# Graph convolutions: the product of x with the root weights, computed inside the gather pass instead of the dense stage

### Which function is being tuned?

```
def _graph_conv(x, src, dst, W_rel, b, W_root):
    agg = jax.ops.segment_sum(x[src], dst, num_segments=N)
    return agg @ W_rel + b + x @ W_root
h = elu(_graph_conv(x, src, dst, W1_rel, b1, W1_root))
h = elu(_graph_conv(h, src, dst, W2_rel, b2, W2_root))
h = elu(_graph_conv(h, src, dst, W3_rel, b3, W3_root))
```

### Which lines change?

The gather passes of layer 1 get the second product. In `sum_messages_phase`, with the new argument `root`, each of the first 50 units also carries one tile of x @ W_root + b: ACT loads the tile's 128 rows of x (two alternating buffers, one of them in `k.att`), PE transposes the two halves between the two steps of the unit, ACT copies them to SBUF (into `row_stats`), PE multiplies after the unit (two matmuls of 256 columns), DVE adds the bias (kept in the 50th tile of `acc`) into the buffer in which the rows lay, and ACT stores it to a new table in DRAM, `root_dram`. One PSUM bank serves both transposes and product. Units 50 to 121 are as before.

In `graph_conv_phase` the rows of x, their transposes and their two matmuls are gone, as are ACT's copy of the sums (`place`) and the bias. PE transposes straight out of `acc`; its code is written out for all 50 tiles instead of a loop. SP loads `root_dram`'s rows, which DVE adds where it added the bias. DVE's order in the gather loop is written with `add` ahead of `begin`.

```diff
+            def root_tile(t, s, first, last):
+                act.wait_ge(root_turned, t + 1)
+                if not first:
+                    act.wait_ge(root_summed, t)
+                act.copy(xT, root_ps[:, 0:D]).then_inc(xT_made, 1)
+                if not first:
+                    act.wait_ge(root_added, t)
+                    act.dma_start(root_dram[bass.ds((t - 1) * P, P), :], (row_1, row_0)[s]).then_inc(root_stored, 16)
+                    if not last:
+                        act.wait_ge(root_stored, t * 16)
+                        act.dma_start((row_1, row_0)[s], table[bass.ds((t + 1) * P, P), :]).then_inc(loaded[1 - s], 16)
...
+            def add_root(t, s):
+                dve.wait_ge(root_summed, t + 1)
+                dve.tensor_tensor((row_0, row_1)[s], root_ps[:, D:2 * D], bias_sb, ALU.add).then_inc(root_added, 1)
...
+                with dve.Fori(0, NTP // 6) as i:
+                    for s in range(6):
+                        add(i * 2 + s // 3, s % 3)
+                        add_root(i * 6 + s, s % 2)
+                        begin(i * 2 + s // 3 + 1, s % 3)
...
+            def turn_root(t, s):
+                pe.wait_ge(loaded[s], (t - s) * 8 + 16)
+                if not before(t, 1):
+                    pe.wait_ge(root_added, t)
+                for c in range(2):
+                    ins = pe.transpose(root_ps[:, c * P:(c + 1) * P], (row_0, row_1)[s][:, c * P:(c + 1) * P], k.ident[:])
+                ins.then_inc(root_turned, 1)
+            def multiply_root(t):
+                pe.wait_ge(xT_made, t + 1)
+                for c in range(2):
+                    ins = pe.matmul(root_ps[:, D:2 * D], xT[:, c * P:(c + 1) * P], w_sb[:, c, :], start=(c == 0), stop=(c == 1))
+                ins.then_inc(root_summed, 1)
+            def root_unit(u):
+                sum_unit(u // 3, u % 3, u < 3, lambda: turn_root(u, u % 2))
+                multiply_root(u)
...
 def graph_conv_phase(...)
-            sp.dma_start(bias_sb[:], bias.partition_broadcast(P)).then_inc(w_in, 16)
-                    sp.wait_ge(turned, t - 3)
-                sp.dma_start(xin[:, s, :], table_in[bass.ds(t * P, P), :]).then_inc(loaded[s], 16)
+                    sp.wait_ge(y_summed, t - 3)
+                sp.dma_start(root[:, s, :], root_dram[bass.ds(t * P, P), :]).then_inc(loaded[s], 16)
...
-            pipeline(act, (place, 0), (take, 1), (exp, 3))
+            pipeline(act, (take, 0), (exp, 2))
...
+            def turn(t):
+                if t >= 2:
+                    pe.wait_ge(aggT_made, t - 1)
+                for c in range(2):
+                    at = t * MSGW + c * P
+                    ins = pe.transpose(t_ps[t % 2][:, c * P:(c + 1) * P], acc[:, at:at + P], k.ident[:])
+                ins.then_inc(turned, 1)
+            def multiply(t):
+                pe.wait_ge(aggT_made, t + 1)
+                if t >= 2:
+                    pe.wait_ge(y_summed, t - 1)
+                for c in range(2):
+                    ins = pe.matmul(y_ps[t % 2][:, 0:D], aggT[:, t % 2, c * P:(c + 1) * P], w_sb[:, c, :],
+                                    start=(c == 0), stop=(c == 1))
+                ins.then_inc(summed, 1)
+            turn(0)
+            turn(1)
+            pe.wait_ge(w_in, 32)
+            for t in range(NTP):
+                multiply(t)
+                if t + 2 < NTP:
+                    turn(t + 2)
...
+                dve.wait_ge(loaded[s], (t - s) * 4 + 16)
...
-                dve.tensor_tensor(y[:, b, :], y_ps[b][:, 0:D], bias_sb[:], ALU.add).then_inc(y_summed, 1)
+                dve.tensor_tensor(y[:, b, :], y_ps[b][:, 0:D], root[:, s, :], ALU.add).then_inc(y_summed, 1)
```

More of the change, by code:

```diff
@@ L1347, in sum_messages_phase @@
         step_summed, step_added = m.sem("step_summed"), m.sem("step_added")
+        if root is not None:
+            w_root, bias, root_dram, row_stats = root
+            w_sb = m.sb("w_root", [P, 2, D])
+            row_0, row_1 = k.att[:, 0:D], m.sb("row_1", [P, D])[:]
+            xT = row_stats[:].rearrange("p t n -> p (t n)")[:, 0:D]
+            root_ps = m.ps("root_ps", [P, BANK])
+            bias_sb = acc[:, NT * MSGW:NT * MSGW + D]
+            w_in, bias_in, acc_cleared, root_stored = (m.sem(n) for n in ("w_in", "bias_in", "acc_cleared", "root_stored"))
+            loaded = [m.sem(f"loaded{s}") for s in range(2)]
+            root_turned, xT_made, root_summed, root_added = (
+                m.sem(n) for n in ("root_turned", "xT_made", "root_summed", "root_added"))
         block = ctx.enter_context(nc.Block())
@@ L1408, in weigh @@
                 ins.then_inc(ready, 1)
+            def root_tile(t, s, first, last):
[9 more added lines that the diff above has]
+                        act.dma_start((row_1, row_0)[s], table[bass.ds((t + 1) * P, P), :]).then_inc(loaded[1 - s], 16)
+            if root is not None:
+                for s in range(2):
+                    act.dma_start((row_0, row_1)[s], table[s * P:(s + 1) * P, :]).then_inc(loaded[s], 16)
+                for c in range(2):
+                    act.dma_start(w_sb[:, c, :], w_root[c * P:(c + 1) * P, :]).then_inc(w_in, 16)
+                act.wait_ge(acc_cleared, 1)
+                act.dma_start(bias_sb, bias.partition_broadcast(P)).then_inc(bias_in, 16)
+                root_tile(0, 0, True, False)
+                root_tile(1, 1, False, False)
+                with act.Fori(1, NTP // 2 - 1) as i:
+                    for s in range(2):
+                        root_tile(i * 2 + s, s, False, False)
+                root_tile(NTP - 2, 0, False, False)
+                root_tile(NTP - 1, 1, False, True)
+                act.wait_ge(root_added, NTP)
+                act.dma_start(root_dram[(NTP - 1) * P:NTP * P, :], row_1).then_inc(root_stored, 16)
+                act.wait_ge(root_stored, NTP * 16)
             if weighted:
@@ L1445, in _, with sum_unit @@
                 begin(0, s)
+            def add_root(t, s):
+                dve.wait_ge(root_summed, t + 1)
+                dve.tensor_tensor((row_0, row_1)[s], root_ps[:, D:2 * D], bias_sb, ALU.add).then_inc(root_added, 1)
             dve.memset(acc, 0.0).then_inc(step_added, 1)
             begin(0, 2)
-            add(0, 0)
-            with dve.Fori(0, units // 3 - 1) as i:
+            done = 0
+            if root is not None:
+                dve.wait_ge(step_added, 1)
+                dve.sem_inc(acc_cleared, 1)
+                dve.wait_ge(bias_in, 16)
+                with dve.Fori(0, NTP // 6) as i:
[3 more added lines that the diff above has]
+                        begin(i * 2 + s // 3 + 1, s % 3)
+                for u in range(NTP // 6 * 6, -(-NTP // 6) * 6):
+                    add(u // 3, u % 3)
+                    if u < NTP:
+                        add_root(u, u % 2)
+                    begin(u // 3 + 1, u % 3)
+                done = -(-NTP // 6) * 2
+            with dve.Fori(done, units // 3 - 1) as i:
                 for s in range(3):
+                    add(i, s)
                     begin(i + 1, s)
[L1452 to L1456, removed]
+            for u in range(units // 3 * 3 - 3, units):
+                add(u // 3, u % 3)
+                if u + 3 < units:
+                    begin(u // 3 + 1, u % 3)
         @block.tensor
         def _(pe):
-            def sum_unit(i, s, first):
+            def sum_unit(i, s, first, between=None):
                 u = i * 3 + s
@@ L1474, in sum_unit @@
                     ins.then_inc(step_summed, 1)
-            for s in range(3):
-                sum_unit(0, s, True)
-            with pe.Fori(1, units // 3) as i:
+                    if r == 0 and between is not None:
+                        between()
+            def turn_root(t, s):
[13 more added lines that the diff above has]
+                multiply_root(u)
+            done = 1
+            if root is None:
+                for s in range(3):
+                    sum_unit(0, s, True)
+            else:
+                pe.wait_ge(w_in, 32)
+                for u in range(6):
+                    root_unit(u)
+                with pe.Fori(1, NTP // 6) as i:
+                    for s in range(6):
+                        sum_unit(i * 2 + s // 3, s % 3, False, lambda: turn_root(i * 6 + s, s % 2))
+                        multiply_root(i * 6 + s)
+                for u in range(NTP // 6 * 6, -(-NTP // 6) * 6):
+                    if u < NTP:
+                        root_unit(u)
+                    else:
+                        sum_unit(u // 3, u % 3, False)
+                done = -(-NTP // 6) * 2
+            with pe.Fori(done, units // 3) as i:
                 for s in range(3):
```

50 lines of the change are left out of this document (14 added, 36 removed).

### Where does the old version spend its time?

How to read it: one execution, slowest core, us unless ns; L and a number is a source line. 1 busy time by engine, 2 the same in 40 slices (tenths; PEclk the granted TensorE clock), 3 DMA queues, 4 the chain that set the end, 5 groups by cost and what they waited for, 6 DMA issues and landing times. The chain is left out here.

```text
span 8689.6 us, 83703 instructions
## 1 busy us (share of the span) xinstructions
PE 4965.4 (57%) x17588; PEld 3832.1 (44%) x17589; DVE 3885.4 (45%) x6919; ACT 961.3 (11%) x2513; POOL 5495.9 (63%) x5860
## 2 busy tenths in 40 slices
PE   0355556455553666685566756666556667355554
PEld 0244445344442444564445644455444554344443
DVE  2466666566667222242222332223522226466666
ACT  0000001100003000030000200001333333100003
POOL 2477772777760777747777567775477770577770
PEclk6677777777776778887778877788777888677776
DMA  2344442444433333333333333333333332544442
GB/s 97 115 119 117 119 117 60 135 117 118 117 102 104 105 105 105 105 106 103 105 105 105 107 103 105 105 105 104 120 105 105 105 105 85 166 119 119 120 118 66
DMA packets 450814, 943.04 MB, mean 109 GB/s; under 512 B 116468, under 2 KB 254328, under 8 KB 449919
## 3 DMA queue, kind: packets, MB, share of 16 engines
q0 software_dynamic: 277216, 753.12, 31.3%
q1 hardware_dynamic: 164315, 186.83, 6.9%
q10 hardware_dynamic: 9072, 1.04, 0.1%
HBM read 868.92 MB, written 78.05 MB: 109 GB/s over the span
## 5 line engine op out<-in xcount | busy, mean ns | idle before, releaser
L1359 POOL DMA_INDIRECT l1aa_messages<-table,l1aa_index x784 | 741.2, 945 | 465.7 <-issue 238.5
L1359 POOL DMA_INDIRECT l2a_messages<-table,l2a_index x784 | 741.2, 945 | 277.9 <-issue 238.5
L1359 POOL DMA_INDIRECT l1ca_messages<-table,l1ca_index x784 | 741.2, 945 | 248.4 <-issue 238.5
L1359 POOL DMA_INDIRECT l1ba_messages<-table,l1ba_index x784 | 741.2, 945 | 248.4 <-issue 238.5
L997 POOL DMA_INDIRECT l3a_messages<-table_h,l3a_index x782 | 744.0, 951 | 238.8 <-issue 235.8
L997 POOL DMA_INDIRECT l0ba_messages<-table_h,l0ba_index x782 | 744.2, 952 | 238.2 <-issue 237.9
L997 POOL DMA_INDIRECT l0aa_messages<-table_h,l0aa_index x782 | 743.9, 951 | 238.2 <-issue 237.9
L1472 PE MATMUL l1aa_sums<-l1aa_messages,l1aa_member 128*128 x1952 | 609.4, 483 | 484.8 <-SPq L1368 477.1
L1472 PE MATMUL l2a_sums<-l2a_messages,l2a_member 128*128 x1952 | 609.6, 483 | 417.4 <-ACT l2a_messages L1407 415.1
L1472 PE MATMUL l1ca_sums<-l1ca_messages,l1ca_member 128*128 x1952 | 609.4, 483 | 390.3 <-SPq L1368 384.1
L1472 PE MATMUL l1ba_sums<-l1ba_messages,l1ba_member 128*128 x1952 | 605.8, 480 | 393.9 <-SPq L1368 384.0
(11 more groups left out here) (683 smaller groups left out, 6832.9 us busy)
## 6 DMA issues: line engine op xcount, KB each, us to landing
table<-l_acc SPq DMA_DIRECT2D x10, 1280.0 KB
l2b_xin<-table SPq DMA_DIRECT2D x100, 128.0 KB, 2.0
l1aa_messages<-table,l1aa_index POOLq DMA_INDIRECT x784, 2.7
l1ba_messages<-table,l1ba_index POOLq DMA_INDIRECT x784, 2.7
l1ca_messages<-table,l1ca_index POOLq DMA_INDIRECT x784, 2.7
l2a_messages<-table,l2a_index POOLq DMA_INDIRECT x784, 2.8
l0aa_messages<-table_h,l0aa_index POOLq DMA_INDIRECT x782, 2.8
l0ba_messages<-table_h,l0ba_index POOLq DMA_INDIRECT x782, 2.8
```

What stands on the lines that cost most here:

```text
L1359: pool.indirect_dma_start(out=ring4[:, g % ROUND, j, 0:D], out_offset=None, in_=table, in_offset=bass.IndirectOffsetOnAxis(ap=index[:, g * ...
```

### How long did it take before?

| | |
|---|---|
| median of 3 runs | 8693.74 us (8688.82 to 8700.88) |
| profiled execution, its own time | 8691.07 us |
| its span, first to last instruction | 8689.6 us |
| mean granted clock of TensorE | 0.768 of full speed |
| PE busy | 4965.4 us (57%) |
| DVE busy | 3885.4 us (45%) |
| ACT busy | 961.3 us (11%) |
| POOL busy | 5495.9 us (63%) |

### Did it help?

Run time went down by 0.87%.

The change made the kernel faster: 8617.85 us (median of 4 runs, 8616.39 to 8619.45) against 8692.27 (4 runs, 8688.82 to 8700.88), ratio 0.9913, 95% interval 0.9896 to 0.9930. That is 74.4 us less; the forecast was 8623 (8602 to 8664), a gain of 70.8. The profiled execution after took 8617.42 us.

The account below looks back on a forecast made before the run. POOL's pace was taken to bound the gather passes, PE l1ac and l1bc, DVE l1cc. Gains of 32.9, 31.9 and 7.5 us, less 1.5 in the passes, gave -70.8: 8623, range 8602 to 8664.

Parts of the forecast that it names:

- The heads: Start of the dense stages: first addition at 5.2 us, giving back 6.3 (l1ac), 6.1 (l1bc) and 8.1 us (l1cc).
- the 1 us that I had charged to POOL's residual loads: Head of l1cc: POOL's four residual loads ahead were taken to cost 1 us, leaving a gain of 8.1.
- The tiles of l1ac and l1bc: Dense loops: DVE bounds next, 1.60 us a tile instead of 2.16, gaining 26.6 and 25.8 us.
- the surcharge of 0.19 over 1.41: Tiles of l1ac and l1bc: 1.60 us taken between 1.41 and 1.69, for loop cost, waits and POOL's store issues.
- POOL's hold: Dense stages: POOL's store issues lengthen DVE's work, 0.10 us in l1cc; as whole-length rival 8669, half 8644, chance 0.12.
- the lower end: Tiles of l1ac and l1bc: DVE's four instructions alone, 1.41 us a tile, 18 us less in all.
- The gather passes: Root work beside the gathers: nothing to 3 us a pass, taken as 0.5 a pass, 1.5 in all.
- the chain: Gather passes: transposes, copy, store and landing, next load and landing, about 5.8 us against a unit every 8.0.
- the ring: Gather passes: 16 groups, 160 us, of lateness are absorbed before POOL waits; some 140 us less groups in use.
- the rival: Gather passes: rows of x come late and POOL waits; gain spent from an 11.3 us chain, 8921 possible; chance 0.05.
- The clock: Thinned dense stage: rival that TensorE's clock falls, a tile then taking 2.12 us, total 8672; chance 0.06.
- l0e's row: Evidence on the clock: l0e, same instructions, PE busy 56.1 of 64.8 us, ran at 1.00 throughout.

Follow-up runs that it names:

- e4: Kernel after, its dense stages again waiting for five transfers (two unused weights and the bias added): 8641.43 us, ratio 0.9923.
- e2: Kernel after, with SP instead of POOL storing the tiles of l1ac and l1bc: 8620.49 us, ratio 0.9900.
- e1: Kernel after, with four buffers of `y` and `low` instead of two in the dense stage: 8613.25 us, ratio 0.9890.
- e8: Kernel after, with four buffers of `y` and `low` and DVE's dense loop written out: 8586.54 us, ratio 0.9876.
- e3: Kernel after without the root product in the gather passes, x @ W_root + b left out of the result: 8629.79 us, ratio 0.9911.
- e6: Kernel after, each root tile's store issued five times in a row, each waiting for the one before: 8953.12 us, ratio 1.0298.
- e5: Kernel after, each root tile's store issued three times in a row, each waiting for the one before: 8617.25 us, ratio 0.9912.
- e10: Kernel before, with four buffers and a shorter elu (one DVE instruction less a tile), without the moved product: 8682.03 us, ratio 0.9987.

### Why was the prediction right, and where it was right for a wrong reason?

*The heads.* Nearly right in size; of the mechanism, e4 shows the part of the three transfers, 8.6 of 22.2 us, and the rest was not taken apart. The entry of l1ac after:

```profile
3791.27 0.82 SPq L2110 DMA_DIRECT2D l1ac_w<-L_gnn_W_rel  x2
...
3791.32 0.63 PE L2140 MATMUL l1ac_t_ps<-k_ident,l1a_acc 128*128 128x128 f32 x4 [3.10 <-PEq L149]
...
3793.83 2.07 PE L2148 MATMUL l1ac_y_ps<-l1ac_w,l1ac_aggT 128*128 128x256 f32 x4 [1.88 <-DMA l1ac_w<-L_gnn_W_rel]
...
3795.94 0.42 DVE L2168 TENSOR_TENSOR l1ac_y<-l1ac_y_ps,l1ac_root 128x256 f32<-128x256 f32 x1 [6.62 <-PE l1ac_y_ps L2148]
```

Transposes done in the shadow of the weights, product at 2.56 us, at half clock 2.07 long, addition at 4.67: forecast 5.2 (5.34 in l1bc). l1cc's 4.72 was the larger miss: its head gave 9.6 in place of 8.1, for the 1 us that I had charged to POOL's residual loads did not show, and this is where most of l1cc's 10.1 comes from; the span of its additions changed by -0.6, where I had taken +0.6.

*The tiles of l1ac and l1bc.* The size 1.60 came out as 1.60, but that was luck: the step that gave it was wrong in what it named. I took the surcharge of 0.19 over 1.41 for the loop and POOL's hold. POOL's part is 0.02 at most (e2), the loop's 0.06 (e1 to e8); the larger part, 0.19 of the mean, is DVE waiting for its own finish (e1), which at 2.16 us a tile had been hidden behind PE. Even the lower end was off for that reason: I took 1.41 from the start of the first instruction to the end of the fourth, but e8 runs at 1.32 a tile (1.35 in the mean, its head included), because the next tile's addition starts before the fourth has ended. Measured, 1.60 is 1.35 and 0.06 for the loop and 0.19 for the wait. The range would have held either way; a reader who had changed POOL or the loop on the strength of that sentence would have gained 1 or 3 us a stage and left the 8 to 9.

*The gather passes.* Right: nothing (e3). One turn of the root work in l1aa after (start, duration, engine, q its sequencer):

```profile
2946.74 0.38 PE L1546 MATMUL l1aa_root_ps<-k_ident,l1aa_row 128*128 128x128 f32 x2
...
2947.16 0.37 ACT L1426 COPY k_row_stats<-l1aa_root_ps 128x256 f32<-128x256 f32 x1 [9.68 <-PE l1aa_root_ps L1546]
2947.30 0.36 ACTq L1429 DMA_DIRECT2D root_dram<-k_att  x1
...
2949.85 0.34 ACTq L1432 DMA_DIRECT2D k_att<-table  x1
...
2953.23 3.50 PE L1534 MATMUL l1aa_sums<-l1aa_messages,l1aa_member 128*128 x8 [3.51 <-SPq L1379]
...
2956.52 0.60 PE L1546 MATMUL l1aa_root_ps<-k_ident,k_att 128*128 128x128 f32 x2
```

The load is issued 3.1 us after the transposes began, and its landing takes 2.3 at the median, so the chain is 5.4 us (forecast 5.8). The next transposes come at 2956.52, and what PE waited for before is SP's relay of a landed group. Not always: at 10 of the 50 units of l1aa PE waited for its rows, 8.4 us in all, which the ring took up. The landings, of the transfers with `root_dram` (stores, and the dense stage's loads) and of those with the row buffer:

```profile
DMA to landing us min/median/max: 2.0/2.2/4.1
```

```profile
DMA to landing us min/median/max: 2.0/2.3/4.3
```

Not one came near the 7.9 us that fed the rival. A size was off beneath: I took a unit to come every 8.0 us, the mean over all 122. The first 50, which carry the root work, come 9.1 us apart (products from 2819.3 to 3265.0 over 49 steps). It is not the root work that makes them slow: by DVE's additions into `acc`, the same units of l1aa come 9.06 us apart in the kernel before. With that the rival's formula gives 50 x (14.1 - 9.1) - 140 = 110 us a pass for e6, which is what was measured, and 50 x (10.1 - 9.1) = 50, inside the ring, for e5. The loss would eat the gain from a chain of about 12.4 us on, not 11.3: there was more room than I had counted.

*The clock.* In l1ac it stayed at 1.00 after the head with PE busy 61.3 of 75.1 us, as l0e's row had said. In l1cc, which I had not examined for this, it did fall: 0.89 over the middle, 0.61 in a stretch of 4.4 us, with PE busy 72.3 of 109.3 us; before, PE was busy for 115.6 of the stage's 131.8. It costs nothing that shows: DVE's additions there are 2.2 to 2.5 us apart at either clock, and at half clock PE's tile takes 2.12. The rule of the Trainium skill that I weighed (TensorE: Matmul & The Clock Gate, HAM oscillation: bursts with idle time between them fall back to the slow clock) was borne out in part in l1cc, where some stretches of 10 us kept 1.00 and others showed 0.83, and not in l1ac; l0e's row spoke rightly for the stage that I had applied it to, and for that alone.

### What carries over to other kernels?

When the engine that bounds a loop is relieved, list the waits of the next engine on its own results: with two buffers and a software-pipelined order, "the tile before last" can be the instruction just issued, and such a wait is invisible as long as another is longer. Work moved into a stage with another bound is free as long as the engines have room and its chain is shorter than the pace of the units that carry it, or what comes late fits in the ring (e5); that pace is to be read where the work lies (9.1 us), not as a mean over the stage (8.0). An edit that is worth little before the bound has moved (e10, 11 us) can be worth nearly as much as the change itself (69 us against 74) once it has: try it again.

### What did the runs show of the hardware that was not expected?

- DVE overlaps the start of an instruction with the end of the one before if it need not wait for its result: 0.34 us from start to start of instructions that last 0.42 (e1). The wait for `y_made` put the addition 0.13 us behind the end of the instruction before it, so it cost some 0.2 us. That is not the price of every such wait: in the same rows L2170, which waits for the addition just before it, starts 0.03 us behind its end, and in l1cc the wait for `elu_made` costs 0.14 inside the loop and 0.03 written out (e8). What sets the price is not shown.
- DVE's short instruction (0.28 us, one operand, SBUF to SBUF) and POOL's issue of a transfer get in each other's way in l1cc of e2: where the issue ended inside the instruction, the instruction ended 0.09 us behind it and took 0.37; where the instruction was over first, the issue ended 0.13 us behind it and took 0.64. Instructions of 0.42 us were not lengthened.
- This loop over four tiles costs DVE 0.06 us a tile at four instructions a tile (l1ac) and 0.13 at six (l1cc), by e1 and e8.
- TensorE's clock went up and down within a stage between its two levels (a mean of 0.61 over 4.4 us of l1cc, 0.89 over its middle, 1.00 in some stretches of 10 us), with PE busy for two thirds of the stage's middle.
- In each pass 50 additions of one PSUM and one SBUF operand and 100 transfers of 128 KB beside the 784 gathers left these at 1.250 us each; the landing that took longest took 4.3 us.
